# A Winograd convolution with its products accumulated across stages and units interleaved

**Profiler page.** The page is one execution under the profiler, slowest core; times in us unless marked ns, Lnnn a source line. Parts: engine busy times, 40 slices in busy tenths (PEclk is TensorE's granted clock), DMA queues, the critical chain, the costliest instruction groups (busy, mean ns, idle before and its releaser), DMA issues.

```text
span 1618.8 us, 53827 instructions
## 1 busy us (share of the span) xinstructions
PE 1478.5 (91%) x21764; PEld 1417.5 (88%) x21764; DVE 1543.7 (95%) x3356; ACT 1000.9 (62%) x1292; POOL 138.1 (9%) x327
## 2 busy tenths in 40 slices
PE   0598998989989899998989989899998989989998
PEld 0498998989979898898989989899898979989998
DVE  5898999999899999999999999999998999999999
ACT  6484674847648475585856748466574856748444
POOL 1102010100201002010010101001020010101000
PEclk9999999999999999999999999999999999999999
DMA  7363735548265383744737365383643747356343
GB/s 215 91 194 99 201 121 142 173 113 241 66 188 147 95 240 90 189 142 109 217 106 213 101 180 157 90 243 95 194 132 93 222 112 207 113 150 179 97 123 94
DMA packets 78283, 241.82 MB, mean 149 GB/s; under 512 B 13744, under 2 KB 28208, under 8 KB 71856
## 3 DMA queue, kind: packets, MB, share of 16 engines
q1 hardware_dynamic: 78000, 237.87, 51.7%
HBM read 80.94 MB, written 77.07 MB: 98 GB/s over the span
## 4 chain that ended last, share of the span: by engine, by line
issue 72%; PE 11%; POOL 7%; DVE 4%; DMA 3%; SPq 1%; ACT 1%; POOLq 0%; ACTq 0%; DVEq 0%
PE ps L359 11%; DMA xt<-w_cols 2%; DMA xt<-x 1%; POOL r L596 1%; POOL r L594 1%; POOL picked L572 1%; POOL dev L585 1%; POOL split_spread L567 0%; DVE diff L645 0%; POOL neg_group L573 0%; POOL split_spread L568 0%; POOL split_mean L568 0%; ACT prod L494 0%; DVE part L696 0%; DVE xt L707 0%
## 5 line engine op out<-in xcount | busy, mean ns | idle before, releaser
L359 PE MATMUL ps<-va,ua 128*128 128x224 f16 (+1 forms) x13824 | 1113.4, 251 | 96.4 <-DMA st<-vr 71.9
L359 PEld LDWEIGHTS ps<-va,ua 128*128 128x128 f16 x13824 | 909.0, 103 | 140.9 <-issue 112.9
L359 PE MATMUL ps<-st,ur 128*128 128x224 f16 (+3 forms) x4608 | 496.3, 250 | 0.0
L444 ACT CAST va<-v 128x1344 f16<-128x1344 f32 (+1 forms) x128 | 150.2, 1173 | 381.2 <-DVE v L665 381.2
L494 ACT ACTIVATE prod<-ps,unscale 128x448 f32<-128x448 f32 (+1 forms) x576 | 315.1, 580 | 45.2 <-PE ps L359 44.8
L359 PEld LDWEIGHTS ps<-st,ur 128*128 128x128 f16 (+1 forms) x4608 | 316.9, 103 | 6.4
L359 PE MATMUL ps<-st,us 128*128 128x224 f16 (+3 forms) x1536 | 290.1, 250 | 0.0
L359 PE MATMUL ps<-st,ul 128*128 128x224 f16 (+3 forms) x1536 | 289.9, 249 | 0.0
L707 DVE SCALAR_TENSOR_TENSOR xt<-part,biases,xt 128x448 f32<-128x448 f32 (+1 forms) x384 | 222.2, 620 | 0.0
L435 ACT ACTIVATE norm<-xt,shift,rstd 128x1008 f32<-128x1008 f32 (+1 forms) x192 | 213.3, 1111 | 0.0
L645 DVE TENSOR_TENSOR diff<-norm 128x896 f32<-128x896 f32 x192 | 185.9, 968 | 14.2 <-ACT norm L435 14.1
(11 more groups left out here) (85 smaller groups left out, 865.7 us busy)
## 6 DMA issues: line engine op xcount, KB each, us to landing
xt<-x SPq DMA_DIRECT2D x32, 1568.0 KB, 11.8
st<-vr SPq DMA_DIRECT2D x288, 174.0 KB, 3.5
out<-xt SPq DMA_DIRECT2D x96, 448.0 KB, 2.7
out<-xt SPq DMA_DIRECT2D x128, 224.0 KB, 3.0
xt<-x SPq DMA_DIRECT2D x32, 784.0 KB, 16.9
st<-vr SPq DMA_DIRECT2D x96, 173.9 KB, 3.8
st<-vr SPq DMA_DIRECT2D x96, 87.0 KB, 2.4
out<-xt SPq DMA_DIRECT2D x32, 112.0 KB, 2.2
```

The lines of the kernel that those rows point to most:

```text
L359: mm = nc.tensor.matmul(ps[at, BANKS * g_par + b, at_cols], lhs, tile_of(i, which, kx), start=(i_term == 0), stop=(i_term == len(terms) - 1))
L444: nc.scalar.copy(to[:, :, :, 1:1 + W].rearrange("p t s c -> p (t s) c"), v[:, 0:n].rearrange("p t s c -> p (t s) c")).then_inc(high_ready, 1)
```

**Old kernel.**

- median of 3 runs: 1623.2 us (1611.35 to 1627.56)
- profiled execution, its span: 1618.8 us
- DVE (VectorE) busy: 1543.7 us, 95%
- PE (TensorE) busy: 1478.5 us, 91%
- ACT (ScalarE) busy: 1000.9 us, 62%
- POOL (GpSimd) busy: 138.1 us, 9%
- DMA: 241.82 MB, mean 149 GB/s
- granted TensorE clock: 9 in tenths or more in all 40 slices

**Reference program.**

```python
def gn(v, G=32, eps=1e-5):                    # v: 32 x 192 x 56 x 56, float32
    g = v.reshape(32, G, 192 // G, 56, 56)    # groups of 6 channels
    m, s = g.mean((2, 3, 4)), g.var((2, 3, 4))
    return (g - m) / sqrt(s + eps)
out = x + conv3x3(gn(x), weight, pad=1) + bias    # 192 -> 192 channels
```

**Modification.** The steps have 4, 3, 4 and 3 tiles. TensorE goes through a step in three stages of two points each, and in each stage through units A, B and R; a unit has two banks, one for each of the two points, and the products of all three stages are accumulated on them. ScalarE copies the two banks after every stage, so that it gets running sums; the weights and the output rows are changed to fit (`halve`, `rows`). The normalised copy of x is gone: VectorE transforms x as it is, 1/deviation is applied in the cast and in the low part, the mean is added to one point, and GpSimd writes the mean into border rows above and below x. The parts of all units are made one step ahead (R was two ahead), the output rows one step behind, and the next x is loaded per unit, after the stores of the step before. The diff, cut:

```diff
-TILES = (4, 4, 4, 2)
+TILES = (4, 3, 4, 3)
@@ PE @@
-for t in (A, B, R):
-    for b in range(BANKS):
-        if (j, t, b) == (2, A, 0) and not last: ...average(0)
-        if (j, t, b) == (2, B, 2) and not last: ...average(1)
-        pe.wait_ge(copied[b], 3 * k + t + 1)
-        bank_of_products(b, g_par, t, j)     # ps[at, BANKS * g_par + b, at_cols], start at each point's first term
+for stage in range(STAGES):
+    for t in (A, B, R):
+        if (j, stage, t) == (2, 0, A) and not last: ...average(0)
+        if (j, stage, t) == (2, 1, B) and not last: ...average(1)
+        pe.wait_ge(copied[t], STAGES * k + stage + 1)
+        stage_of_products(stage, t, j)       # ps[at, CHAINS * t + chain, 0:n * W], start only in stage 0
@@ ACT @@
-nc.scalar.activation(norm[...], xt[:, par, t, top:bottom], ACT.Identity, bias=shift[...], scale=rstd[...])
-nc.scalar.copy(high, v)
+nc.scalar.mul(high, v, rstd[:, par, t:t + 1])
+copy_stage(0, k, A, j)
+high(k + 1, R, par_n, jn)
+if j == 1 and not final: sum_x(p, p_par, B, m + par, 2)
+if j == 2 and not final: sum_squares(p, p_par, R, 8)
+copy_stage(0, k, B, j)
+copy_stage(0, k, R, j)
+if j == 1 and not final: sum_squares(p, p_par, A, 4)
+high(k + 1, A, par_n, jn)
+copy_stage(1, k, A, j)
+copy_stage(1, k, B, j)
+if j == 1 and not final: sum_x(p, p_par, R, m + par, 5)
+copy_stage(1, k, R, j)
+if j == 2 and not final: deviation(p)
+high(k + 1, B, par_n, jn)
+copy_stage(2, k, A, j)
+if j == 1 and not final: sum_squares(p, p_par, B, 7)
+copy_stage(2, k, B, j)
+if j == 0 and not final: sum_x(p, p_par, A, m + par, 0)
+copy_stage(2, k, R, j)
@@ DVE, the way back @@
-tensor_tensor(sums, m13, m24, ALU.add)                  # 2 * n * W elements
-tensor_tensor(difs, m13, m24, ALU.subtract)
-four times scalar_tensor_tensor(part[row], ...)
-twice scalar_tensor_tensor(y half, part half, bias, y half)
-tensor_tensor(y rows 0 and 3, m05, y rows 0 and 3, ALU.add)
+scalar_tensor_tensor(rest, prod[stage 0], 2.0, prod[stage 1], ALU.mult, ALU.subtract)   # halve
+tensor_tensor(part[0], plus0, plus2, ALU.add)                                            # rows
+three times scalar_tensor_tensor(part[row], ...)
+scalar_tensor_tensor(y, part, bias, y)                  # all four rows at once
@@ DVE, the order of one step @@
+differences(R), transform(R) of k + 1; rows(k - 1, A); low(k + 1, R); add_x(k - 1, A)
+j == 2: group_means(p)
+differences(A), transform(A) of k + 1; rows(k - 1, B); low(k + 1, A); add_x(k - 1, B)
+j == 2: group_variances(p)
+differences(B) of k + 1; rows(k - 1, R); transform(B) of k + 1; add_x(k - 1, R)
+j == 2: group_inverse(p)
+halve(k, A); low(k + 1, B); halve(k, B); halve(k, R)
@@ POOL @@
+for t in (R, A, B):
+    nc.gpsimd.tensor_scalar(xt[:, par, t, 0:H + 2:H + 1], zeros, neg_group[:, t:t + 1], None, ALU.subtract)
+nc.gpsimd.tensor_scalar(mean6[:, par], neg_group[:], -6.0, None, ALU.mult)
```

More of the change, by code:

```diff
@@ L213, in preact_conv @@
         products = sem("products")
[L214 to L219, removed]
+        copied = [sem(f"copied{t}") for t in range(3)]
+        halved = sem("halved")
+        rowed = [sem(f"rowed{t}") for t in range(3)]
+        finished = [sem(f"finished{t}") for t in range(3)]
+        y_stored = [[sem(f"y_stored{p}{t}") for t in range(3)] for p in range(2)]
         STACK_INC = 4 * 16
         UNIT_INC = [16, 16, 32]
-        PAIR_STORED = STEPS * sum(UNIT_INC)
-        SUMS, EXTRA = 7, 2
-        FREE = 2
+        STEP_PRODUCTS = 3 * STAGES
+        SUMS = 9
         CREDIT = 16
@@ L289, in _, with body @@
             for par in (0, 1):
[L290 to L293, removed]
+                for t in (A, B, R):
+                    sp.sem_inc(y_stored[par][t], CREDIT)
+            sp.wait_ge(low_ready[R], 1)
+            stack(0, 0)
             sp.wait_ge(weights_ready, 1)
-            def body(m, last=False):
+            def body(m, first=False, last=False):
                 for par in (0, 1):
@@ L298, in body @@
                     final = last and par == 1
[L299 to L304, removed]
+                    image = 4 * m + 2 * par
                     for j in range(STEPS):
                         k = 8 * m + 4 * par + j
-                        for t in (A, B, R):
-                            sp.wait_ge(finished, 3 * k + t + 1 + FREE)
+                        if not (final and j == STEPS - 1):
+                            sp.wait_ge(low_ready[R], k + 2)
@@ L309, in body @@
                             sp.sem_inc(sp_passed, 1)
-                            store(first, par, t, j)
-                        if not (final and j >= 2):
-                            sp.wait_ge(low_ready[R], k + 3)
+                            if not (first and (par, j) == (0, 0)):
+                                sp.wait_ge(products, STEP_PRODUCTS * k)
                             sp.sem_inc(sp_passed, 1)
-                            sp.wait_ge(products, 3 * BANKS * (k + 1))
-                            stack((j + 2) % STEPS, j % 2)
@@ L317, in _ @@
-            with sp.Fori(0, PAIRS // 2 - 1) as m:
+                            stack((j + 1) % STEPS, (j + 1) % 2)
+                        if not (first and (par, j) == (0, 0)):
+                            for t in (A, B, R):
+                                sp.wait_ge(finished[t], k)
+                                sp.sem_inc(sp_passed, 1)
+                                store(image - (2 if j == 0 else 0), par if j else 1 - par, t, (j - 1) % STEPS)
+                        if j == 0 and not final:
+                            for t in (A, B, R):
+                                sp.wait_ge(y_stored[1 - par][t], STEPS * UNIT_INC[t] * (m + par) + CREDIT)
+                                sp.sem_inc(sp_passed, 1)
+                                load(image + 2, 1 - par, t)
@@ L318, in _ @@
+            body(0, first=True)
+            with sp.Fori(1, PAIRS // 2 - 1) as m:
                 body(m)
             body(PAIRS // 2 - 1, last=True)
+            for t in (A, B, R):
+                sp.wait_ge(finished[t], STEPS * PAIRS)
+                store(IMAGES - 2, 1, t, STEPS - 1)
             for par in (0, 1):
-                sp.wait_ge(y_stored[par], PAIR_STORED * PAIRS // 2 + CREDIT)
+                for t in (A, B, R):
+                    sp.wait_ge(y_stored[par][t], STEPS * UNIT_INC[t] * (PAIRS // 2) + CREDIT)
@@ L339, in bank_of_products @@
                 couts = slice(0, P) if t != R else slice(P, CH)
-                for s in (2 * b, 2 * b + 1):
-                    at_cols = slice((s % 2) * n * W, (s % 2 + 1) * n * W)
+                for chain in range(CHAINS):
+                    s = CHAINS * stage + chain
                     def parts(i, part, kx):
@@ L358, in bank_of_products @@
                             at = slice(0, P) if t != R else slice(i * REST, (i + 1) * REST)
-                            mm = nc.tensor.matmul(ps[at, BANKS * g_par + b, at_cols], lhs, tile_of(i, which, kx),
-                                                  start=(i_term == 0), stop=(i_term == len(terms) - 1))
+                            mm = nc.tensor.matmul(ps[at, CHAINS * t + chain, 0:n * W], lhs, tile_of(i, which, kx),
+                                                  start=(stage == 0 and i_term == 0),
+                                                  stop=(i_term == len(terms) - 1), skip_group_check=stage > 0)
                 mm.then_inc(products, 1)
@@ L377, in body @@
                     k = STEPS * n + j
[L378 to L383, removed]
[L384 to L386 removed]
+                    for stage in range(STAGES):
+                        for t in (A, B, R):
+                            if stage == 0 and t != R:
+                                pe.wait_ge(low_ready[t], k + 1)
+                                pe.wait_ge(stacked[j % 2][t], STACK_INC * (2 * n + j // 2 + 1))
+                            if (j, stage, t) == (2, 0, A) and not last:
                                 pe.wait_ge(means_split, n + 2)
                                 average(0)
[L389 removed]
+                            if (j, stage, t) == (2, 1, B) and not last:
                                 pe.wait_ge(spread_ready, n + 2)
                                 average(1)
[L393 to L394 removed]
+                            pe.wait_ge(copied[t], STAGES * k + stage + 1)
+                            stage_of_products(stage, t, j)
             with pe.Fori(0, PAIRS - 1) as n:
@@ L461, in _, with copy_stage @@
+            def copy_stage(stage, k, t, j):
+                n, c = TILES[j] * W, t // 2
+                act.wait_ge(products, STEP_PRODUCTS * k + 3 * stage + t + 1)
+                if stage == 0:
+                    act.wait_ge(halved, 3 * k + t + 1)
+                else:
+                    act.wait_ge(rowed[t], k + 1)
+                nc.scalar.mul(prod[:, t, stage, :, 0:n], ps[:, CHAINS * t:CHAINS * (t + 1), 0:n], unscale[:, c:c + 1])\
+                  .then_inc(copied[t], 1)
             act.wait_ge(cleared, 1)
@@ L475, in _, with body @@
```

(164 more changed lines are left out.)

242 lines of the change are left out of this document (78 added, 164 removed).

**After the run.** Change in run time: +10.9%.

The changed kernel takes 1794.6 us (median of 4 runs, 1790.35 to 1796.17) against 1617.3 us before, measured beside it: 1.109 times as long, 95% interval 1.102 to 1.116. The forecast was faster, 1568 us.

What follows compares the result with a forecast made beforehand. VectorE was taken to bound the kernel, with TensorE's 90.1 us a pair the new floor (1535 us); after stalls, 3 us a pair gained, 48 us, less 1 or 2 us of ending, gave 1575 us. Predicted 1568 us, range 1532 to 1622.

Steps and rivals of the forecast that it cites:

- What bounds the kernel: Kernel before: VectorE bounds it, busy 94.6 of 95.6 us in a pair, with TensorE at 90.1 us.
- VectorE's saving: VectorE, per pair: 9.8 us of elements and 3 to 5 us of fixed costs go, leaving about 81 us.
- The stalls: TensorE's waits in the changed kernel: 1.5 to 4 us a pair, 2.5 likely.
- the next x landing late: ScalarE's first pass, late in the step before the first three-tile step: the new x may not have landed.
- the crowded ScalarE step: First three-tile step: four ScalarE passes, 11.4 us, fall into it, while its 18 chains take about 19 us.
- the averaging behind GpSimd work: Second averaging on TensorE: only four stages, 11 us, after the step begins, behind VectorE and GpSimd work.
- The floor: TensorE's unchanged 90.1 us a pair: at most 5.5 us a pair can go, 88 us over 16 pairs, 1535 us.
- The sum: Whole kernel: 3 us a pair gained, 48 us, less 1 or 2 us of longer ending, gives 1575 us.
- with few stalls: Whole kernel, favourable case: few of the expected stalls occur, giving 1545 us.
- The longer ending: End of the kernel: takes 1 or 2 us off the 48 us gained.
- The other side: Late x, crowded step and averaging exceed 6 us TensorE idle a pair: period over 96 us, about 1640 us.

**Why the prediction was wrong.**

**The main cause.** TensorE waits in the third step of each pair for the group spread (how far the channels of the next pair spread about their group's mean), which it needs for the second of two small averaging matmuls. GpSimd now delivers it later, because it writes the border rows of x first, and TensorE comes to it 1.8 us earlier than before. The wait is 3.4 us, and 5.3 us of products at half clock follow it. With only the border writes moved behind the spread the kernel took 1696.5 us, 98 us less than the changed kernel's 1794.6; with the averaging two units later on TensorE instead, 1700.7. The second cause is ScalarE: four of its passes over the next x stand among the copies that free TensorE's banks in the first three-tile step. With the passes cut to a quarter it took 1725.7 us, 69 less (one run). With the passes cut and the border writes moved, 1647.0, against 1610.7 for the kernel before beside it.

**What bounds the kernel.** The prediction said that VectorE bounds the kernel before. The runs bear that out: VectorE is busy 97% of the steady stretch there, and a TensorE loop of two pairs a turn, with half the jumps, changed nothing (1612.8 us).

**VectorE's saving.** The prediction put VectorE at about 81 us a pair, 13.6 less. The profiled pair shows 83.6, 11.0 less, and the kernel's VectorE time fell from 1543.7 to 1383.8 us, 10.0 a pair. That is the right mechanism and somewhat too large a size; the saving lies off the critical path of the changed kernel.

**The stalls, the step that failed.** The prediction named the next x landing late, the crowded ScalarE step and the averaging behind GpSimd work, and sized all of them at 1.5 to 4 us a pair, 2.5 likely. The second and third step lose 13.2 us a pair in the changed kernel against 1.6 before, 11.6 more. The averaging and the crowded step were the right mechanisms, the size off by a factor of four to five. What the late x adds is not separated by any run: ScalarE waits 35.3 us for it in 11 pairs, in front of the passes that sum x. With the passes cut it waits 71.4 us in 12 pairs and the second step still loses only 2.0 us, so without the long passes behind it the late x costs little. Two things were left out of the term. First, GpSimd's chain was never added up. It takes 7.2 us, and it starts only after VectorE has read the group means, which stands behind the rows and the addition of unit A. In one pair the means are read at 887.3 us of the profile, the spread comes at 894.7, and TensorE has reached the averaging at 891.4. Second, an idle TensorE was priced at the idle time alone, while the two chains (14 products each) after this wait ran at a granted clock of 0.50 and cost another 2.2 us a pair.

**The floor.** The prediction took TensorE's busy time of a pair, 90.1 us, as what was left once VectorE was relieved. With both losses taken away (border writes moved, passes cut) the period was 98.9 us, 1.1 more than before, with VectorE busy 86%. Of it 88.7 us are products; 5.5 are lost at the end of a pair and in the two slow chains after it, 2.1 at the two averagings, mostly their own work, and 2.6 in small waits. In the changed kernel TensorE's idle time at the end of a pair looks like this, ScalarE's copies first, then TensorE:

```profile
824.99 1.38 ACT L448 ACTIVATE prod<-ps,unscale 128x336 f32<-128x336 f32 x3
```

```profile
824.54 0.24 PE L366 MATMUL ps<-st,us 128*64 128x168 f16 x2
828.67 1.06 PE L366 MATMUL ps<-va,ua 128*128 128x224 f16 x9 [3.89 <-issue]
```

The copy that the first unit of the next step needs is the first of three, done by 825.5, and the parts and stacking transfers of that step had been ready by 819.9; TensorE starts 3.1 us after the copy with no releaser in the profile. Inside the second step, where TensorE's loop doesn't jump, it starts within 0.1 us of the copy it waits for (876.16 and 876.22). That the 3.1 us are the price of the jump is argued, not shown: the longer loop was tried only in the kernel before, where TensorE idles at the end of a pair with and without a jump. The Trainium skill, "Runtime: NRT & Kernel Launch", section "Instruction fetch mechanics", says that a taken branch whose target lies outside the fetched pages stalls the engine. A stall of that kind would fit this place; no run here separates it. Measured is that the 5.5 us a pair between the period of 95.6 and the busy time of 90.1 were not to be had. The pair read was also a short one: the mean period before is 97.8 us. The floor was taken from a busy time, and not from what recurs on TensorE from pair to pair.

**The sum.** The prediction's 1545 us "with few stalls" doesn't follow from its own lower bound: 1.5 us of stalls leave 4 us a pair, 1559 us. The longer ending, put at 1 or 2 us, measured 3.8 us. Both are small beside the stalls.

**The other side.** The prediction said that over 6 us of TensorE idle a pair would give a period over 96 us and 1640 us. That is the way it went, by the crowded step and the averaging, and far beyond that time: TensorE idles 10.9 of 108.1 us in the profiled pair, and its busy time rose by 7 us beside. Slower had been given one chance in ten.

**What to carry to other kernels.**

When work is taken off the bounding engine, add up the short chains through the other engines that the next engine in line must meet, instruction by instruction, against the moment at which it reaches them. Here 2.7 us of side work stood in front of a signal, and moving it behind the signal brought 98 us, 6.5 us a pair. Allow for a half-clock stretch after a wait of TensorE besides the wait itself: here it cost 2.2 us more after each wait for the spread, though after waits of like length elsewhere it sometimes stayed out. A floor is the period of a pair with everything that recurs on the engine, the idle time at the end of a pair and the side matmuls included, and not its busy time.

**What the hardware showed that was not expected.**

- A wait of 3.4 us on TensorE was followed by 5.3 us at a granted clock of 0.50: chains of 14 matmuls of 224 columns took 2.6 to 2.75 us instead of 1.4. Without the wait they didn't slow down.
- The length of the idle time alone doesn't decide it. At the end of a pair TensorE idled 3.4 to 4.2 us; slow chains followed in 10 of 11 pairs of the changed kernel, but in only 4 of 11 with ScalarE's passes cut to a quarter. In that kernel the chains after 3.60 us ran slow (granted clock 0.65 over 902.2 to 906.5 us) and those after 3.85 us did not (1.00 over 799.6 to 804.0).
- GpSimd's operations on three or four elements a partition differ widely: 0.19 us and 1.23 us (`r<-r`) in the statistics of one pair (the same `r<-r` took 0.27 us in the kernel before), and the same `dev` operations 0.98 and 0.75 us right behind the border writes, 0.23 and 0.19 us with these moved away. A border write of 112 elements took 0.82 us in the one place and 1.10 us in the other (means of 33 and 36).
